# Fetching 128 of 13,312 table rows one by one from SyncE, with addresses from registers

## The chip, the cores and the metric

The kernel runs on one core of a Trainium2 chip. Its time is that of one execution on the device, in microseconds (us); the median of several runs is given. One execution is also taken by the hardware profiler, and all rows below are from that one.

## The reference

A batch of 512 examples looks up 26 embedding tables (64 floats a row), passes the looked-up rows through linear layers and layer norms, takes all pair products of the resulting 33 tokens, and ends in a small perceptron:

```python
e = jnp.stack([tbl_0[ids[:, 0]], ..., tbl_25[ids[:, 25]]], axis=1)      # 512 x 26 x 64
x = layer_norm(dense_t @ Wd.T, gd, bd)                                  # the dense token
y = layer_norm(jnp.einsum('bnd,ed->bne', e, Ws), gs, bs)
y = jnp.einsum('bne,pn->bep', y, Wsi)                                   # 26 rows become 32 tokens
y = jnp.swapaxes(layer_norm(y, gsi, bsi), 1, 2)
T = jnp.concatenate([x[:, None, :], y], axis=1)                         # 33 tokens of 128
Zflat = jnp.einsum('bnd,bmd->bnm', T, T)[:, TRIL_I, TRIL_J]
z = layer_norm(Zflat @ Wl.T, gl, bl) * mask                             # 384 features in use
h = jnp.concatenate([z, dense_t], axis=1)
h = jnp.maximum(h @ W_top1 + b_top1, 0.0)
h = jnp.maximum(h @ W_top2 + b_top2, 0.0)
return h @ W_top3
```

Everything is float32. All tables lie behind each other in one DRAM array `in_table`, so a lookup is one row of 256 bytes at (start of its table) + (id).

## The kernel before

The batch is cut into four tiles (t = 0 to 3) of 128 examples. The 128 x 26 = 3,328 rows of a tile lie in SBUF as 13 groups (`GROUPS`) of two halves of 128 rows, one row on each partition: `rows[:, g, half, :]`. The groups are worked on in four chunks (m = 0 to 3) of 4, 3, 3 and 3 groups (`PAIRS`).

- **GpSimd** adds the table starts to the ids once (L297) and then does nothing but the 104 gathers of L310: each fetches 128 rows by an indirect DMA (one half of one group). All tiles use the same 13 places in `rows`, so before a chunk of a later tile it waits until the TensorE products that read those places are through (`mix_done`).
- **TensorE** (L316 on, written out by hand as a list of steps) transposes the rows of a chunk as soon as its gathers have landed (`transpose_rows`, L378, waits for `gathered[m]`), multiplies them with `quad` (L387) to get each row's variance, then mixes the scaled rows over the tables (`mix_tables`, L396), widens them to tokens (L409), takes the token products (L432), and for the features of the tile before it runs the interaction layer (L459), L476, L486 and L554. In its queue `top2(1)` (L486) stands just ahead of `transpose_rows(3, 3)`, and `top3(1)` (L554), `mix_tables(3, 2)` (L396) and `quad_rows(3, 3)` (L387) stand just behind it.
- **ScalarE** copies between PSUM and SBUF (`rows_t` L701, `mix` L706), applies the layer of L827 whose result `top3` reads, and takes square roots. **VectorE** does the row products and sums, scales the rows in place (L1140, which `mix_tables` waits for), and the tokens.
- **SyncE** starts the loads of weights and inputs (L272 to L282), waits for the first chunk's gathers, starts the five loads of `w1` and `w2` (L286, L288), and then waits for the outputs to store them (L290).

The order on each engine is the order in which the functions are called; there is no scheduler.

Of the kernel before, what the change touches and what calls it, by code (L numbers as in the profile page):

```python
# [7 lines left out]
N_SP = 26  # L8
D_SP = 64
E = 128  # L10
# [6 lines left out]
P = 128  # L17
# [4 lines left out]
TILES = BATCH // P  # L22
HALF = P // 2
GROUPS = HALF * N_SP // P
CHUNKS = 4
# [4 lines left out]
PAIRS = [list(range(0 if m == 0 else LAST_OF[m - 1] + 1, LAST_OF[m] + 1)) for m in range(CHUNKS)]  # L30
# [29 lines left out]


def dlrm_tower(nc, table, ids, first, setup_a, setup_b, w_pairs, w_dense_token, w_top1, w_top1_dense, w_top2,
               dense, w_dense, bias2, bias_s, out):
    F32, I32 = mybir.dt.float32, mybir.dt.int32
    ALU, ACT, AX = mybir.AluOpType, mybir.ActivationFunctionType, mybir.AxisListType
    HT = H1 // P
# [2 lines left out]
    with ctx:  # L69
        def sb(name, shape, dt=F32):  # L70
            return ctx.enter_context(nc.sbuf_tensor(name, shape, dt))

        def bank(name, cols=512):
            return ctx.enter_context(nc.psum_tensor(name, [P, cols], F32))
# [1 line left out]

        ids_sb = sb("ids_sb", [P, TILES + 1, 2 * GROUPS], I32)
        idx = sb("idx", [P, TILES, 2 * GROUPS], I32)
        rows = sb("rows", [P, GROUPS, 2, D_SP])
        F = sb("first_sb", [P, first.shape[1]])  # L80
        A = sb("setup_a_sb", [P, setup_a.shape[1]])
        B = sb("setup_b_sb", [P, setup_b.shape[1]])
# [2 lines left out]
        def part(of, at, n):  # L85
            at[0] += n
            return of[:, at[0] - n:at[0]]
# [7 lines left out]
        ident = part(A, a_at, P)  # L95
# [82 lines left out]
        p_mix = bank("p_mix")  # L178
# [6 lines left out]
        def sems(*names):  # L185
            return [ctx.enter_context(nc.semaphore(name)) for name in names]

        ids_in, first_in, a_in, b_in, wp_in, w1_in, w1_d_in, w2_in, wd_in, dn_in, b2_in, bs_in, last_ready, mix_last_out = sems(
            "ids_in", "first_in", "a_in", "b_in", "wp_in", "w1_in", "w1_d_in", "w2_in", "wd_in", "dn_in", "b2_in", "bs_in", "last_ready", "mix_last_out")
        ones_made, dve_step, idx_made = sems("ones_made", "dve_step", "idx_made")  # L190


# [12 lines left out]
        gathered = sems(*[f"gathered{m}" for m in range(CHUNKS)])  # L205
# [33 lines left out]
        def n(t, m=0):  # L239

            return CHUNKS * t + m + 1

        def free_after(eng, sem, count):

            if count > 0:
                eng.wait_ge(sem, count)
# [17 lines left out]
        def chunk_cols(g, m):  # L264

            lo = max(FIRST_EX[g], EX * m)
            hi = min((P * g + P - 1) // N_SP, EX * m + EX - 1) + 1
            return (lo - EX * m) * PROJ, (hi - EX * m) * PROJ, lo - FIRST_EX[g], hi - FIRST_EX[g]

        @block.sync  # L270
        def _(sp):
            sp.dma_start(ids_sb[:, :, :], ids).then_inc(ids_in, 16)  # L272
            sp.dma_start(F[:, :], first).then_inc(first_in, 16)
            sp.dma_start(wd[:, :, :], w_dense).then_inc(wd_in, 16)
            sp.dma_start(dn[:, :, :], dense).then_inc(dn_in, 16)
            sp.dma_start(A[:, :], setup_a).then_inc(a_in, 16)
            sp.dma_start(w1_d[:, :, :], w_top1_dense).then_inc(w1_d_in, 16)
            sp.dma_start(b2_row[:, :], bias2).then_inc(b2_in, 16)
            sp.dma_start(ws_last[D_SP:D_SP + 1, :], bias_s).then_inc(bs_in, 16)
            sp.dma_start(B[:, :], setup_b).then_inc(b_in, 16)  # L280
            sp.dma_start(wp[:, :, :], w_pairs).then_inc(wp_in, 16)
            sp.dma_start(wx[:, :], w_dense_token).then_inc(wp_in, 16)  # L282

            sp.wait_ge(gathered[0], 32 * len(PAIRS[0]))
            for k in range(3):
                sp.dma_start(w1[:, k, :], w_top1[:, k, :]).then_inc(w1_in, 16)  # L286
            for k in range(HT // 2):
                sp.dma_start(w2[:, 2 * k:2 * k + 2, :], w_top2[:, 2 * k:2 * k + 2, :]).then_inc(w2_in, 16)  # L288
            sp.wait_ge(out_put, TILES)
            sp.dma_start(out, y_sb[:, :]).then_inc(stored, 16)  # L290
            sp.wait_ge(stored, 16)


        @block.gpsimd
        def _(pool):
            pool.wait_ge(ids_in, 16)
            pool.tensor_tensor(idx[:, :, :], ids_sb[:, 0:TILES, :],  # L297
                               ids_sb[:, TILES:TILES + 1, :].broadcast_to([P, TILES, 2 * GROUPS]), ALU.add)\
                .then_inc(idx_made, 1)
            pool.wait_ge(idx_made, 1)  # L300

            for t in range(TILES):
                for m in range(CHUNKS):
                    if t:

                        pool.wait_ge(mix_done, n(t - 1, min(m + 1, CHUNKS - 1)))
                    for g in PAIRS[m]:
                        for half in range(2):
                            c = half * GROUPS + g
                            pool.indirect_dma_start(  # L310
                                out=rows[:, g, half, :], out_offset=None, in_=table,
                                in_offset=bass.IndirectOffsetOnAxis(ap=idx[:, t, c:c + 1], axis=0))\
                                .then_inc(gathered[m], 16)

# [2 lines left out]
        def _(pe):  # L317
# [10 lines left out]
            for k in range(2):  # L328
                mm = pe.matmul(p_a[:, :], wd[:, k, :], dn[:, k, :], start=(k == 0), stop=(k == 1))
# [43 lines left out]
            def transpose_rows(t, m):  # L373

                free_after(pe, rt_out, n(t, m) - 1)
                pe.wait_ge(gathered[m], 32 * len(PAIRS[m]) * (t + 1))
                for i, g in enumerate(PAIRS[m]):
                    mm = pe.transpose(p_rt[:, i * P:(i + 1) * P],  # L378
                                      rows[:, g, :, :].rearrange("p h d -> p (h d)"), ident)
                mm.then_inc(rt_done, 1)  # L380

            def quad_rows(t, m):

                pe.wait_ge(rt_out, n(t, m))
                free_after(pe, prod_done, n(t, m) - 1)
                for i in range(len(PAIRS[m])):
                    mm = pe.matmul(p_q[:, i * P:(i + 1) * P], rows_t[:, i, :], quad[:, :], start=True, stop=True)  # L387
                mm.then_inc(q_done, 1)

            def mix_tables(t, m):  # L390

                pe.wait_ge(rows_scaled, n(t, m))
                free_after(pe, mix_out, n(t, m) - 1)
                for i, g in enumerate(NEEDS[m]):
                    lo, hi, j0, j1 = chunk_cols(g, m)
                    mm = pe.matmul(p_mix[:, lo:hi], rows[:, g, :, :].rearrange("p h d -> p (h d)"),  # L396
                                   proj[:, g, j0:j1, :], start=(i == 0), stop=(i == len(NEEDS[m]) - 1),
                                   skip_group_check=True)
                mm.then_inc(mix_done, 1)
# [36 lines left out]
            def turn_features(t):  # L436

                to, to_b, _, _ = places(t)
                pe.wait_ge(zb_made, t + 1)
                if t == 0:  # L440
                    pe.wait_ge(wf_ready, 1)
                if to is p_a:
                    free_after(pe, out_put, t)
                pe.transpose(to_b[0:EXTRA, 0:P], zb[:, 0:EXTRA], ident)

                pe.matmul(to_b[0:1, 0:P], ones[:, 0:1], xt[:, t * P:(t + 1) * P], start=True, stop=True)
                for c in range(PAIR_CHUNKS):
                    mm = pe.transpose(to[:, c * P:(c + 1) * P], zp[:, c * P:(c + 1) * P], ident)
                mm.then_inc(zt_done, 1)
# [563 lines left out]
        def _(dve):  # L1013
# [103 lines left out]

            def row_products(t, m):

                k, g0 = len(PAIRS[m]), PAIRS[m][0]  # L1120
                dve.wait_ge(q_done, n(t, m))
                free_after(dve, q_red, n(t, m) - 1)
                dve.tensor_tensor(prod[:, 0:k, :, :], p_q[:, 0:k * P].rearrange("p (g h d) -> p g h d", h=2, d=D_SP),  # L1123
                                  rows[:, g0:g0 + k, :, :], ALU.mult).then_inc(prod_done, 1)
# [7 lines left out]

            def scale_rows(t, m):

                k, g0 = len(PAIRS[m]), PAIRS[m][0]
                here = rows[:, g0:g0 + k, :, :]
                dve.wait_ge(q_rooted, n(t, m))
                dve.reciprocal(q_inv[:, 0:k, :], q_std[:, 0:k, :]).then_inc(q_inverted, 1)
                dve.wait_ge(q_inverted, n(t, m))
                dve.tensor_tensor(here, here, q_inv[:, 0:k, :].unsqueeze(3).broadcast_to([P, k, 2, D_SP]),  # L1140
                                  ALU.mult).then_inc(rows_scaled, 1)
# [309 lines left out]
```

## Time and profile before

| | |
|---|---|
| median of 3 runs | 176.59 us (175.39 to 176.62) |
| profiled execution | 175.36 us |
| its span, first to last instruction | 173.6 us |
| mean granted TensorE clock | 0.951 |
| TensorE busy | 146.9 us (85%) |
| VectorE, ScalarE, GpSimd busy | 116.1, 96.4, 101.3 us |
| packets on GpSimd's queue, on SyncE's | 3328, 1926 |

Busy time is what the engine's own instructions take. DMA-issuing instructions of SyncE are not counted as busy and show only in its queue's timeline (SPq). The GpSimd gathers (DMA_INDIRECT) are counted. A row of the chain of waits names what the end hung on at that point; a row of the waits names what an engine stood idle for.

### The profile page before, as it was taken

The page shows a single profiled execution, that of the slowest core. Times are in us where ns is not written, and L with a number is a line of the kernel's source. Part 1 is how long each engine was busy: PE and PEld are TensorE (multiplying, and loading weights), DVE is VectorE, ACT ScalarE, POOL GpSimd, SP SyncE. Part 2 cuts the span into 40 slices and gives each one's busy share as a digit, 9 for nine tenths or more (in the row PEclk, how much of TensorE's full clock was granted, in tenths as well). Part 3 has the DMA queues.
Part 4 walks back from the last instruction along what each step waited for, and adds up shares of the span by engine and source line. Part 5 has one row for each costly group of instructions (what it writes and reads, how often), then busy time and mean ns, then how long its engine had stood idle before and what let it go on. Part 6 is the DMA issues. An engine that isn't in the chain of part 4 may idle for free.

```text
span 173.6 us, 4665 instructions
## 1 busy us (share of the span) xinstructions
PE 146.9 (85%) x1868; PEld 116.9 (67%) x1868; DVE 116.1 (67%) x228; ACT 96.4 (56%) x217; POOL 101.3 (58%) x109
## 2 busy tenths in 40 slices
PE   0799859879589976682999999979899999998994
PEld 1444355559185754652989978769788777878992
DVE  1289897666837888946069989646789866663450
ACT  3024127666538588783549578674766778432141
POOL 3777777777777777777777777777777100000000
PEclk9999987997969999996599999999999999999999
DMA  5993811111111111111111111111111000000000
GB/s 124 330 376 58 301 29 30 25 34 23 30 28 32 27 29 24 26 30 23 33 27 30 29 28 29 24 26 34 23 30 26 15 4 0 6 6 0 0 4 0
DMA packets 5276, 8.48 MB, mean 49 GB/s; under 512 B 1891, under 2 KB 2277, under 8 KB 5126
## 3 DMA queue, kind: packets, MB, share of 16 engines
q0 software_dynamic: 3328, 3.41, 10.3%
q1 hardware_dynamic: 1926, 4.76, 8.2%
q8 instruction: 15, 0.25, 0.6%
q14 instruction: 7, 0.06, 0.1%
HBM read 8.17 MB, written 0.00 MB: 47 GB/s over the span
## 4 chain that ended last, share of the span: by engine, by line
POOL 57%; issue 19%; PE 17%; DMA 2%; DVE 2%; ACT 1%; POOLq 1%; DVEq 0%; ACTq 0%
POOL rows L310 57%; PE p_a L459 2%; PE p_q L527 2%; PE p_mix L396 2%; DMA rows<-in_table,idx 1%; PE p_y L512 1%; PE p_b L486 1%; PE p_rt L545 1%; DMA ids_sb<-in_ids 1%; PE p_g L432 1%; DVE zb L1170 1%; POOLq L69 1%; PE p_a L554 1%; PE p_y L409 1%; PE p_a L461 1%
## 5 line engine op out<-in xcount | busy, mean ns | idle before, releaser
L310 POOL DMA_INDIRECT rows<-in_table,idx x104 | 100.7, 968 | 31.7 <-issue 31.4
L1147 DVE TENSOR_REDUCE y_var<-sq 128x16 f32<-128x512 f32 x32 | 20.6, 678 | 8.9 <-ACT sq L749 8.6
L396 PE MATMUL p_mix<-proj,rows 128*128 128x192 f32 (+4 forms) x128 | 24.2, 341 | 0.0
L396 PEld LDWEIGHTS p_mix<-proj,rows 128*128 128x128 f32 x128 | 22.5, 220 | 0.7 <-DVE rows L1140 0.6
L378 PE MATMUL p_rt<-setup_a_sb,rows 128*128 128x128 f32 x52 | 9.9, 308 | 14.2 <-DMA rows<-in_table,idx 14.2
L409 PE MATMUL p_y<-mix,ws_g 64*128 64x256 f32 x120 | 19.5, 413 | 1.8 <-ACT p_y L720 1.6
L749 ACT ACTIVATE sq<-p_y 128x512 f32<-128x512 f32 x30 | 16.5, 591 | 6.4 <-PE p_y L409 6.4
L1161 DVE TENSOR_TENSOR tok<-p_y,y_inv 128x512 f32<-128x512 f32 x30 | 19.6, 685 | 0.4
L378 PEld LDWEIGHTS p_rt<-setup_a_sb,rows 128*128 128x128 f32 x52 | 6.2, 154 | 20.1 <-issue 19.4
L720 ACT ACTIVATE p_y<-seed 128x512 f32<-128x512 f32 x30 | 17.4, 599 | 2.0 <-DVE tok L1161 1.9
L387 PE MATMUL p_q<-quad,rows_t 128*128 128x128 f32 x104 | 15.9, 295 | 0.6 <-ACT rows_t L701 0.6
L701 ACT ACTIVATE rows_t<-p_rt 128x384 f32<-128x384 f32 (+1 forms) x16 | 8.3, 516 | 14.4 <-PE p_rt L378 14.4
L1123 DVE TENSOR_TENSOR prod<-p_q,rows 128x384 f32<-128x384 f32 (+1 forms) x16 | 9.4, 585 | 9.8 <-PE p_q L387 9.8
L409 PEld LDWEIGHTS p_y<-mix,ws_g 64*128 64x128 f32 x120 | 12.2, 193 | 5.0 <-issue 1.8
L387 PEld LDWEIGHTS p_q<-quad,rows_t 128*128 128x128 f32 x104 | 14.4, 209 | 1.6 <-ACT rows_t L701 0.8
L432 PE MATMUL p_g<-tok 128*32 128x34 f32 x1024 | 14.1, 202 | 0.9 <-DVE tok L1161 0.5
L432 PEld LDWEIGHTS p_g<-tok 128*32 128x32 f32 x1024 | 11.5, 112 | 3.8 <-issue 1.2
L459 PE MATMUL p_a<-zt,wp 128*128 128x128 f32 x96 | 13.3, 281 | 0.6 <-ACT wp L772 0.6
L459 PEld LDWEIGHTS p_a<-zt,wp 128*128 128x128 f32 x96 | 12.0, 194 | 1.6 <-ACT zt L796 0.9
L706 ACT ACTIVATE mix<-p_mix 128x512 f32<-128x512 f32 x15 | 8.9, 591 | 7.4 <-PE p_mix L396 7.3
L1154 DVE RECIPROCAL y_inv<-y_std 128x32 f32<-128x32 f32 x16 | 5.6, 348 | 8.8 <-ACT y_std L755 8.3
L733 ACT ACTIVATE grams<-p_g 128x272 f32<-128x272 f32 x16 | 10.2, 637 | 2.1 <-PE p_g L432 2.0
(171 smaller groups left out, 224.5 us busy)
## 6 DMA issues: line engine op xcount, KB each, us to landing
rows<-in_table,idx POOLq DMA_INDIRECT x104
w<-in_w_top SPq DMA_DIRECT2D x5, 256.0 KB, 4.2
wp<-in_w_pairs SPq DMA_DIRECT2D x1, 1024.0 KB, 8.7
dn<-in_dense SPq DMA_DIRECT2D x1, 512.0 KB, 4.7
w_d<-in_w_top_dense SPq DMA_DIRECT2D x1, 512.0 KB, 7.5
setup_b_sb<-in_setup_b SPq DMA_DIRECT2D x1, 479.0 KB, 7.9
setup_a_sb<-in_setup_a SPq DMA_DIRECT2D x1, 439.0 KB, 6.7
first_sb<-in_first SPq DMA_DIRECT2D x1, 145.0 KB, 2.6
```

The source lines that it names most:

```text
L310: pool.indirect_dma_start(out=rows[:, g, half, :], out_offset=None, in_=table, in_offset=bass.IndirectOffsetOnAxis(ap=idx[:, t, c:c + 1], ...
L378: mm = pe.transpose(p_rt[:, i * P:(i + 1) * P], rows[:, g, :, :].rearrange("p h d -> p (h d)"), ident)
L387: mm = pe.matmul(p_q[:, i * P:(i + 1) * P], rows_t[:, i, :], quad[:, :], start=True, stop=True)
L396: mm = pe.matmul(p_mix[:, lo:hi], rows[:, g, :, :].rearrange("p h d -> p (h d)"), proj[:, g, j0:j1, :], start=(i == 0), stop=(i == len(NEE ...
L409: mm = pe.matmul(y_half(t, m, half)[:, lo:lo + COLS // 2], ws_g[d, :], mix[d, lo:lo + COLS // 2], start=False, stop=True, skip_group_check ...
L432: mm = pe.matmul(p_g[32 * j:32 * j + 32, s * GRAM:(s + 1) * GRAM], tok[:, m % 2, b, 2:GRAM], tok[:, m % 2, b, :], start=True, stop=True)
L459: pe.matmul(to[:, o * P:(o + 1) * P], wp[:, c, o * P:(o + 1) * P], zt[:, c, :], start=(c == 0), stop=False)
L720: act.activation(y_half(t, m, half).rearrange("p (b q) -> p b q", q=PROJ), seed[:, :].unsqueeze(1).broadcast_to([P, EX, PROJ]), ACT.Copy). ...
L733: act.activation(grams[:, :, m * SLOTS:(m + 1) * SLOTS].rearrange("p c s -> p s c"), p_g[:, 0:SLOTS * GRAM].rearrange("p (s c) -> p s c", ...
L749: act.activation(sq[:, half * COLS:(half + 1) * COLS], y_half(t, m, half), ACT.Square, scale=float(PROJ) ** -0.5).then_inc(y_squared, 1)
L1147: dve.tensor_reduce(y_var[:, half * EX:(half + 1) * EX], sq[:, half * COLS:(half + 1) * COLS].rearrange("p (b q) -> p b q", q=PROJ), AX.X, ...
L1161: dve.tensor_tensor(tok[:, m % 2, b, 2:GRAM], y_half(t, m, half).rearrange("p (b q) -> p b q", q=PROJ), y_inv[:, b].unsqueeze(2).broadcast ...
```

## The change

The very last gather (tile 3, group 12, second half: 128 rows) is taken from GpSimd's list. SyncE fetches these 128 rows instead, one by one: after the weight loads it waits for a small array of the 128 ids (`own_sb`, on one partition, loaded by a new DMA, second in SyncE's queue), and for each id loads it into a register, adds the table's start, and starts a DMA of one row to its partition. TensorE's `transpose_rows(3, 3)` waits for these DMAs too (`own_landed`, 16 x 128). Beside this, the three groups of chunk 3 have places of their own in `rows` for the last tile (`slot`), so `rows` has 16 places, and GpSimd's wait for `mix_done` before the last chunk is gone.

```diff
-        rows = sb("rows", [P, GROUPS, 2, D_SP])
+        rows = sb("rows", [P, GROUPS + len(PAIRS[CHUNKS - 1]), 2, D_SP])
+        own_sb = sb("own_sb", [1, P], I32)
...
+        def slot(t, g):
+
+            return g + len(PAIRS[CHUNKS - 1]) if t == TILES - 1 and g in PAIRS[CHUNKS - 1] else g
...
             sp.dma_start(ids_sb[:, :, :], ids).then_inc(ids_in, 16)
+            sp.dma_start(own_sb[:, :], own_ids).then_inc(own_in, 16)
             sp.dma_start(F[:, :], first).then_inc(first_in, 16)
...
                 sp.dma_start(w2[:, 2 * k:2 * k + 2, :], w_top2[:, 2 * k:2 * k + 2, :]).then_inc(w2_in, 16)
+            sp.wait_ge(own_in, 16)
+            g = GROUPS - 1
+            for p in range(P):
+                f = (P * g + p) % N_SP
+                v = sp.value_load(own_sb[0:1, p:p + 1])
+                sp.dma_start(rows[p:p + 1, slot(TILES - 1, g), 1, :], table[bass.ds(v + starts[f], 1), :])\
+                    .then_inc(own_landed, 16)
             sp.wait_ge(out_put, TILES)
...
-                    if t:
+                    if t and (t, m) != (TILES - 1, CHUNKS - 1):
                         pool.wait_ge(mix_done, n(t - 1, min(m + 1, CHUNKS - 1)))
                     for g in PAIRS[m]:
-                        for half in range(2):
+                        for half in range(1 if (t, g) == (TILES - 1, GROUPS - 1) else 2):
                             c = half * GROUPS + g
                             pool.indirect_dma_start(
-                                out=rows[:, g, half, :], out_offset=None, in_=table,
+                                out=rows[:, slot(t, g), half, :], out_offset=None, in_=table,
...
-                pe.wait_ge(gathered[m], 32 * len(PAIRS[m]) * (t + 1))
+                if (t, m) == (TILES - 1, CHUNKS - 1):
+                    pe.wait_ge(own_landed, 16 * P)
+                    pe.wait_ge(gathered[m], 32 * len(PAIRS[m]) * (t + 1) - 16)
+                else:
+                    pe.wait_ge(gathered[m], 32 * len(PAIRS[m]) * (t + 1))
...
+    own_ids = np.ascontiguousarray(x["ids"].reshape(TILES, 2, GROUPS, P)[TILES - 1, 1, GROUPS - 1][None, :]).astype(np.int32)
```

The other edits put `slot(t, g)` where `g` stood in the readers of `rows` (L378, L396 and, on VectorE, the row products and the scaling).

On SyncE, the end of the queue before:

```order
L282 DMA wx<-in_w_dense_token 32x512
L286 DMA w<-in_w_top 128x512 [waits gathered0]
L286 DMA w<-in_w_top 128x512 x2
L288 DMA w<-in_w_top 128x512 x2
L290 DMA out_y<-y_sb 1x512 [waits out_put]
L69 UNCONDITIONAL_BRANCH [waits stored]
```

and now (the three rows of L299 and L300 come 128 times; ISA is the address arithmetic in registers, three operations in one instruction):

```order
L288 DMA wx<-in_w_dense_token 32x512
L292 DMA w<-in_w_top 128x512 [waits gathered0]
L292 DMA w<-in_w_top 128x512 x2
L294 DMA w<-in_w_top 128x512 x2
L299 TENSOR_LOAD own_sb [waits own_in]
L300 ISA
L300 DMA rows<-in_table 1x64
...
L303 DMA out_y<-y_sb 1x512 [waits out_put]
```

SyncE had five DMA issues and a long wait there; it now has 384 instructions more between the last weight load and that wait.

On TensorE, around the transposes of the last chunk, before:

```order
L486 MATMUL p_b<-h,w 128x128 [waits h1_out]
L486 MATMUL p_b<-h,w 128x128 x7
L378 MATMUL p_rt<-setup_a_sb,rows 128x128 [waits gathered3,rt_out]
L378 MATMUL p_rt<-setup_a_sb,rows 128x128 x2
L554 MATMUL p_a<-h,setup_b_sb 1x128 [waits h2_out]
L554 MATMUL p_a<-h,setup_b_sb 1x128
L396 MATMUL p_mix<-proj,rows 128x96 [waits mix_out,rows_scaled]
```

and now, with the new line numbers:

```order
L503 MATMUL p_b<-h,w 128x128 [waits h1_out]
L503 MATMUL p_b<-h,w 128x128 x7
L395 MATMUL p_rt<-setup_a_sb,rows 128x128 [waits gathered3,own_landed,rt_out]
L395 MATMUL p_rt<-setup_a_sb,rows 128x128 x2
L571 MATMUL p_a<-h,setup_b_sb 1x128 [waits h2_out]
L571 MATMUL p_a<-h,setup_b_sb 1x128
L413 MATMUL p_mix<-proj,rows 128x96 [waits mix_out,rows_scaled]
```

Nothing is moved on TensorE; one wait (`own_landed`) is added.

## Rows read from the trace of the kernel before

**Rows 1.** The page's chain that ended last: shares of the span, by engine, by line.
```profile
POOL 57%; issue 19%; PE 17%; DMA 2%; DVE 2%; ACT 1%; POOLq 1%; DVEq 0%; ACTq 0%
```

**Rows 2.** Waits of TensorE: engine line, releaser, us in total, times, longest.
```profile
PE p_rt L378 <- DMA rows<-in_table,idx: 14.2, 9, 3.2
```

**Rows 3.** GpSimd's gathers: duration ns min/median/max; below, its idle time before them.
```profile
L310 POOL DMA_INDIRECT rows<-in_table,idx x104: 940/944/1562, 3.3 to 134.4; - x104
...
  issue: 31.4, 103
  POOL idx L297: 0.3, 1
```

**Rows 4.** The chain's end of the gathers, in order of time: start, us, what.
```profile
133.16 0.94 POOL rows L310
134.10 0.30 issue
134.41 2.42 DMA rows<-in_table,idx
136.83 0.14 issue
```

**Rows 5.** Timeline, all engines, 112 to 140 us: start, us, instructions, [idle before, releaser].
```profile
114.52 0.63 PE L378 MATMUL p_rt<-setup_a_sb,rows 128*128 128x128 f32 x4 [1.20 <-DMA rows<-in_table,idx]
...
134.59 2.05 PE L486 MATMUL p_b<-h,w 128*128 128x128 f32 x16
...
136.71 0.60 ACT L827 ACTIVATE h<-p_b,setup_b_sb 128x128 f32<-128x128 f32 x2
136.97 0.52 PE L378 MATMUL p_rt<-setup_a_sb,rows 128*128 128x128 f32 x3 [0.33 <-DMA rows<-in_table,idx]
137.19 0.56 DVE L1140 TENSOR_TENSOR rows<-rows,q_inv 128x384 f32<-128x384 f32 x1
137.42 0.30 PEld L554 LDWEIGHTS p_a<-h,setup_b_sb 128*1 128x1 f32 x4 [0.17 <-ACT h L827]
137.94 1.17 PEld L396 LDWEIGHTS p_mix<-proj,rows 128*128 128x128 f32 x8 [0.23 <-DVE rows L1140]
138.05 0.27 ACT L863 ACTIVATE y_sb<-p_a 1x128 f32<-1x128 f32 x1 [0.53 <-PE p_a L554]
138.22 0.46 ACT L701 ACTIVATE rows_t<-p_rt 128x384 f32<-128x384 f32 x1
```

**Rows 6.** Busy time in two stretches: us, PE, PEld, DVE, ACT, POOL busy (instructions), PEclk, DMA share, GB/s.
```profile
100.00:136.80 36.80, 34.02 (x556) 29.54 (x554) 27.77 (x50) 25.53 (x59) 27.12 (x28) 1.00 0.15 28
137.00:173.60 36.60, 33.17 (x429) 28.52 (x429) 19.31 (x37) 16.21 (x42) 0.00 (x0) 1.00 0.01 2
```

**Rows 7.** SyncE's queue: start, us, DMA issues.
```profile
0.74 0.38 SPq L272 DMA_DIRECT2D ids_sb<-in_ids  x1
...
3.06 0.43 SPq L277 DMA_DIRECT2D w_d<-in_w_top_dense  x1
3.53 0.33 SPq L278 DMA_DIRECT2D b_row<-in_bias  x1
3.92 0.30 SPq L279 DMA_DIRECT2D ws_last<-in_bias_s  x1
4.26 0.36 SPq L280 DMA_DIRECT2D setup_b_sb<-in_setup_b  x1
...
17.13 0.91 SPq L288 DMA_DIRECT2D w<-in_w_top  x2
172.01 0.26 SPq L290 DMA_DIRECT2D out_y<-y_sb  x1
```

**Rows 8.** Timeline of GpSimd's start, and of three gathers.
```profile
2.60 0.38 POOL L297 TENSOR_TENSOR idx<-ids_sb 128x104 int32<-128x104 int32 x1 [2.16 <-DMA ids_sb<-in_ids]
3.26 1.09 POOL L310 DMA_INDIRECT rows<-in_table,idx  x1 [0.28 <-POOL idx L297]
4.66 0.94 POOL L310 DMA_INDIRECT rows<-in_table,idx  x1 [0.30 <-issue]
...
16.08 1.09 POOL L310 DMA_INDIRECT rows<-in_table,idx  x1 [0.30 <-issue]
```

**Rows 9.** Timeline of the two first transposes on TensorE, tile 0.
```profile
15.84 0.42 PEld L378 LDWEIGHTS p_rt<-setup_a_sb,rows 128*128 128x128 f32 x4 [0.76 <-DMA rows<-in_table,idx]
...
23.48 0.52 PE L378 MATMUL p_rt<-setup_a_sb,rows 128*128 128x128 f32 x3 [2.65 <-DMA rows<-in_table,idx]
```

More of the change, by code:

```diff
@@ L62, in dlrm_tower @@
 def dlrm_tower(nc, table, ids, first, setup_a, setup_b, w_pairs, w_dense_token, w_top1, w_top1_dense, w_top2,
-               dense, w_dense, bias2, bias_s, out):
+               dense, w_dense, bias2, bias_s, own_ids, starts, out):
     F32, I32 = mybir.dt.float32, mybir.dt.int32
@@ L186, in sems @@
             return [ctx.enter_context(nc.semaphore(name)) for name in names]
-        ids_in, first_in, a_in, b_in, wp_in, w1_in, w1_d_in, w2_in, wd_in, dn_in, b2_in, bs_in, last_ready, mix_last_out = sems(
-            "ids_in", "first_in", "a_in", "b_in", "wp_in", "w1_in", "w1_d_in", "w2_in", "wd_in", "dn_in", "b2_in", "bs_in", "last_ready", "mix_last_out")
+        ids_in, first_in, a_in, b_in, wp_in, w1_in, w1_d_in, w2_in, wd_in, dn_in, b2_in, bs_in, own_in, own_landed, last_ready, mix_last_out = sems(
+            "ids_in", "first_in", "a_in", "b_in", "wp_in", "w1_in", "w1_d_in", "w2_in", "wd_in", "dn_in", "b2_in", "bs_in", "own_in", "own_landed", "last_ready", "mix_last_out")
         ones_made, dve_step, idx_made = sems("ones_made", "dve_step", "idx_made")
@@ L375, in transpose_rows @@
                 free_after(pe, rt_out, n(t, m) - 1)
-                pe.wait_ge(gathered[m], 32 * len(PAIRS[m]) * (t + 1))
+                if (t, m) == (TILES - 1, CHUNKS - 1):
[3 more added lines that the diff above has]
+                    pe.wait_ge(gathered[m], 32 * len(PAIRS[m]) * (t + 1))
                 for i, g in enumerate(PAIRS[m]):
                     mm = pe.transpose(p_rt[:, i * P:(i + 1) * P],
-                                      rows[:, g, :, :].rearrange("p h d -> p (h d)"), ident)
+                                      rows[:, slot(t, g), :, :].rearrange("p h d -> p (h d)"), ident)
                 mm.then_inc(rt_done, 1)
@@ L395, in mix_tables @@
                     lo, hi, j0, j1 = chunk_cols(g, m)
-                    mm = pe.matmul(p_mix[:, lo:hi], rows[:, g, :, :].rearrange("p h d -> p (h d)"),
+                    mm = pe.matmul(p_mix[:, lo:hi], rows[:, slot(t, g), :, :].rearrange("p h d -> p (h d)"),
                                    proj[:, g, j0:j1, :], start=(i == 0), stop=(i == len(NEEDS[m]) - 1),
@@ L1118, in row_products @@
             def row_products(t, m):
-                k, g0 = len(PAIRS[m]), PAIRS[m][0]
+                k, g0 = len(PAIRS[m]), slot(t, PAIRS[m][0])
                 dve.wait_ge(q_done, n(t, m))
@@ L1133, in scale_rows @@
             def scale_rows(t, m):
-                k, g0 = len(PAIRS[m]), PAIRS[m][0]
+                k, g0 = len(PAIRS[m]), slot(t, PAIRS[m][0])
                 here = rows[:, g0:g0 + k, :, :]
@@ L1438 @@
               "bias2": np.asarray(x["b_top2"], np.float32).reshape(1, H2),
-              "bias_s": np.asarray(x["L0_rec_bs"], np.float32).reshape(1, E)}
+              "bias_s": np.asarray(x["L0_rec_bs"], np.float32).reshape(1, E), "own_ids": own_ids}
     arrays = {f"in_{k}": np.ascontiguousarray(v) for k, v in arrays.items()}
@@ L1444 @@
     out = nc.dram_tensor("out_y", (1, BATCH), mybir.dt.float32, kind="ExternalOutput").ap()
-    dlrm_tower(nc, *args, out)
+    dlrm_tower(nc, *args, [int(v) for v in starts] + [table.shape[0]], out)
     r = run_bass_kernel_spmd(nc, [arrays], core_ids=[0])
```

## The prediction

> **What bounds the kernel now.** I read the chain of waits first. 57% of it are GpSimd's gathers and 19% the gaps between them ("issue") [rows 1]: up to 136.8 us the chain is one gather behind the other. TensorE waited nine times for gathers, 14.2 us in all [rows 2]. The gathers never wait for anything but themselves: 103 gaps sum to 31.4 us, 0.30 us each, beside a median of 944 ns, so one costs 1.25 us [rows 3]. The last starts at 134.41 us and has landed at 136.83 [rows 4].
>
> By the share of that chain each gather less would give 1.25 us. The second thing to read is where TensorE stands when the last one lands, and that says otherwise. Its last wait of size for a gather is 1.20 us at 114.52. From there it catches up with its own work: ahead of the last transposes it was in L486 until 134.59 + 2.05 = 136.64 and then idle for 0.33 us [rows 5]. From 100 to 136.8 us it is busy 34.0 of 36.8 us, and behind it 33.2 of 36.6, at full clock in both [rows 6]. So near its end the chain of gathers is hardly the later of two chains that run side by side.
>
> **The change, part by part.**
>
> *One gather less on GpSimd.* The last gather is now the one of 133.16 us [rows 4], so the gathered rows land at about 136.83 - 1.25 = 135.58. TensorE cannot take them before 136.64, so the transposes gain 0.33 us at most. Do the steps behind them gain it too? L554 started at 137.42, and its weight load was released by ScalarE's L827, which ended at 136.71 + 0.60 = 137.31. L396 started at 137.94, released by VectorE's L1140, which ended at 137.19 + 0.56 = 137.75 [rows 5]. Neither comes from the last gather. The one reader of the transposes is ScalarE's L701 at 138.22, and it stands behind L863, which waited for L554 [rows 5]. The 0.33 us thus goes into a longer idle time ahead of L554: what is late next is L827. The gain is between 0 (all of it is lost there) and 0.33 us (the idle times named are an artefact of modelled matmul ends); I take 0.1, nearer to the rows of L554 and L396.
>
> *GpSimd's wait before the last chunk, and the places of their own.* Since no gap of the 103 is longer for a semaphore [rows 3], taking the wait away is worth 0. The new places change no instruction's size.
>
> *One small DMA more at SyncE's start.* It delays everything behind it by one issue of one partition: 0.34 to 0.39 us from start to start [rows 7]. The ids go ahead of it, so GpSimd is not delayed. The set-up work that is delayed had 0.76 us to spare at the first transposes, and 2.65 us at the second [rows 9]; later waits (1.20 us at 114.52 [rows 5]) would take up any rest. Worth 0. If that cover were gone it would cost its 0.39 us.
>
> *128 rows on SyncE.* This is the one that decides. SyncE is free from 17.13 + 0.91 = 18.04 us [rows 7]; nothing else is queued behind the rows but the store of the output, at 172. Only `transpose_rows(3, 3)` waits for them, and behind it all of TensorE's queue. Time is from 18.04 to 136.83, where the gathers land now. A landing takes 1.48 us after the end of the issue: the ids were issued by 0.74 + 0.38 = 1.12 and used at 2.60 [rows 7, 8]. So (136.83 - 1.48 - 18.04) / 128 = **0.916 us for a row** is the point from which it hurts. A row is three instructions and three gaps:
> - the DMA issue: one-partition issues took 0.33, 0.30 and 0.26 us, the longest of 128 partitions 0.43 [rows 7]. I take 0.32, bounds 0.26 and 0.43;
> - the gaps: 0.04 to 0.06 each (3.92 + 0.30 to 4.26; 3.53 + 0.33 to 3.92 [rows 7]): 0.12 for three, at most 0.18;
> - the address arithmetic, three register operations in one instruction: no row shows one. At least a gap, 0.04, at most the shortest whole issue, 0.26; I take 0.10;
> - the load of a register from SBUF: no row shows one. At least a gap, 0.04; at most the whole round trip of a DMA to memory, 2.60 - 0.74 = 1.86 [rows 7, 8]. I take 0.30, since the nearest rows are trips between a sequencer and what lies on the chip: 0.28 us from the end of L297 to the gather that waits for it, 0.30 between gathers [rows 3, 8].
>
> Sum: 0.32 + 0.12 + 0.10 + 0.30 = 0.84 us for a row, 107.5 us for 128, the last issued at 125.6 and landed at 127.0 us: 9.8 us to spare. Bounds: 0.46 a row (landed at 78 us), and 2.73 a row (landed at 369 us, the kernel longer by 232). The load may cost up to 0.916 - 0.54 = 0.38 us before anything shows.
>
> The Trainium skill (DMA: Bandwidth & Descriptors, "Latency and other measured facts") puts the floor of a `tensor_load` at about 600 ns. By it, a row would be 1.14 us. It speaks against this change; no row here shows one. The same skill (Runtime: NRT & Kernel Launch, "Instruction fetch mechanics") states about 200 ns for each register loaded from DRAM, by which a row would be 0.74 us and all would land by 114 us.
>
> *What the rows do to the gathers.* 128 transfers of 256 bytes beside a DMA share of 0.15 [rows 6] are one hundredth of the 13,312 rows that the gathers bring. Gathers that GpSimd started while SyncE was issuing took 0.94 us (4.66) and 1.09 us (16.08) [rows 8]. Worth 0; at most 0.15 us for each of some 86 gathers (107.5 / 1.25), which would make GpSimd's chain, and the end with it, 13 us later.
>
> **Sum.** -0.1 + 0 + 0 + 0: the profiled execution would go from 175.36 to 175.3 us. It lies 1.23 us under the median of 176.59, at the lower of the values seen (175.39, 176.59, 176.62); against the median the forecast is 176.59 - 0.1 = **176.5 us**, no change. Less than 1% (1.8 us) can't be told from no change here.
>
> **The rivals.**
> 1. *The register load is dearer than 0.38 us, SyncE is late, TensorE waits for it* (ends slower). Place: the wait of `transpose_rows(3, 3)`. It decides from 0.916 us a row on, and each 0.01 us above costs 1.3 us, since TensorE behind it is busy to the end [rows 6] and can't catch up. At 0.45 us a load (0.99 a row): 18.04 + 126.7 + 1.5 = 146.2, 9.4 us late: 186.0. For it: the margin is 0.08 us a row and two of four terms have no row. Against it: the nearest rows leave room. Chance of a load between 0.38 and 0.55: 0.12.
> 2. *The load costs twice my nearest row, 0.60 us or more.* 1.14 a row: 18.04 + 145.9 + 1.5 = 165.4, 28.6 us late: 205 us. Chance 0.08. This is what the Trainium skill's floor (same page and section) gives.
> 3. *SyncE's issues slow GpSimd's gathers,* as the one of 16.08 us may have been: 0.15 us each gives 176.6 + 13 = 190 us. Against it the gather at 4.66, with issues on both sides of it. Chance 0.04.
> 4. *The whole 1.25 us reaches the end,* the waits named behind the transposes being no real ones: 175.3 us. Against it TensorE's L486 until 136.64. Chance 0.03; inside 1% as well.
> 5. *Something gives more than one gather's 1.25 us.* Nothing in the profile does. Chance 0.02.
>
> **The numbers.** The forecast has 0.71, rivals 1 to 5 have 0.12, 0.08, 0.04, 0.03 and 0.02. Within 1%: the forecast, rival 4, and 0.01 of rival 1 (just over the point): 0.75. Slower: 0.11 + 0.08 + 0.04 = 0.23. Faster: 0.02. The range begins at 175.0: the lowest run, 175.39, less 0.33. Upward it has to take in part of rival 1, to leave out no more than 0.2: it ends at that rival's 186.0 us, which leaves out half of it (0.06), rival 2 and most of rival 3 (0.03), and below rival 5: 0.19. The forecast's own range is 175.0 to 177.
>
> **What would show it.** In SyncE's queue: 128 triples from 18.4 us on, 0.84 us apart, the last at about 126. If they are more than 0.916 apart, the release of the last transposes is a DMA of `rows` from SyncE, and the waits of TensorE show one long one there. GpSimd: 103 gathers, 0.30 us between them, the last starting at 133.2. TensorE: the last transposes at 136.7, straight behind L486's work, with idle time ahead of L554 and L396 larger by 0.3 us and their starts where they were. The first transposes at 15.84 still. A spacing of the triples above 0.92 us, or gathers over 1.0 us while SyncE issues, would make the prediction wrong.

## The result and the profile after

The changed kernel takes **184.73 us** (median of 4 runs, 184.28 to 184.86) against 176.45 us for the kernel before in the same session (median of 4, 175.39 to 176.62). The ratio is 1.048 (95% interval 1.045 to 1.052): 8.3 us slower, where no change was forecast. The time lies inside the stated range only because that range had been stretched up to rival 1's 186.0 us; rival 1 is what happened, and the forecast of 176.5 us is missed by 8.2.

| | before | after |
|---|---|---|
| profiled execution | 175.36 us | 184.86 us |
| span | 173.6 us | 183.0 us |
| mean granted TensorE clock | 0.951 | 0.944 |
| packets on SyncE's queue | 1926 | 2184 |
| GpSimd's gathers | 104 | 103 |

The first view to read is TensorE's timeline near its end (after; start, us, instructions, [idle before, releaser]), which answers to [rows 5]:

```profile
114.85 0.63 PE L395 MATMUL p_rt<-setup_a_sb,rows 128*128 128x128 f32 x4
...
135.17 2.05 PE L503 MATMUL p_b<-h,w 128*128 128x128 f32 x16
144.46 0.87 PE L395 MATMUL p_rt<-setup_a_sb,rows 128*128 128x128 f32 x3 [7.23 <-issue]
145.26 1.01 PE L571 MATMUL p_a<-h,setup_b_sb 128*1 128x128 f32 x4
146.20 2.50 PE L413 MATMUL p_mix<-proj,rows 128*128 128x96 f32 x8
...
150.38 0.77 PE L449 MATMUL p_g<-tok 128*32 128x34 f32 x64
```

In the before trace the last two of these rows are

```profile
137.94 1.36 PE L396 MATMUL p_mix<-proj,rows 128*128 128x96 f32 x8
...
140.91 0.77 PE L432 MATMUL p_g<-tok 128*32 128x34 f32 x64
```

The last transposes start at 144.46 us, where they started at 136.97. TensorE stands idle for 7.23 us ahead of them. The releaser is given as "issue": this profile names none. GpSimd can hardly be it, for its last gather ended ten microseconds before (after, GpSimd's timeline, which answers to the gathers of [rows 4]):

```profile
133.52 1.13 POOL L323 DMA_INDIRECT rows<-in_table,idx  x1 [0.30 <-issue]
```

SyncE's one-row fetches by instruction (after; duration ns min/median/max, first and last start in us) show what ran until then; nothing in the profile before answers to the first three:

```profile
L299 SPq TENSOR_LOAD <-own_sb x128: 464/487/683, 17.4 to 142.5; - x128
L300 SPq FUSED_REGOPS  x128: 42/46/55, 17.9 to 143.0; - x128
L300 SPq MOVE rows<-in_table x128: 29/29/37, 18.0 to 143.1; - x128
L300 SPq DMA_DIRECT2D rows<-in_table x128: 257/265/313, 18.1 to 143.2; - x128
```

From the first load to the last there are 127 rows in 142.5 - 17.4 = 125.1 us: **0.985 us a row**. Of this the load is 0.487, the arithmetic 0.046, a MOVE 0.029, the DMA's issue 0.265; the rest, 0.158, is four gaps. There are four instructions to a row and not three: the MOVE stands in neither the section on the change nor the prediction. The last issue ended at 143.4, and TensorE went on at 144.46.

So the transposes start 144.46 - 136.97 = 7.5 us later. Of this, 6.9 us are more idle time (7.23 where there was 0.33), and 0.6 us is that the work ahead of the wait was later too (L503 starts at 135.17, before 134.59). This 0.6 us costs nothing of its own: SyncE's end sets the start of the transposes, and with L503 earlier the wait would only be longer. In the six other kernels below in which SyncE feeds the last chunk, that step starts between 134.50 and 136.87.

The span is 9.4 us longer, so some 2 us are still missing. The busy time by stretch (after; us, PE, PEld, DVE, ACT, POOL, PEclk, DMA share, GB/s) shows more:

```profile
137.20:144.40 7.20, 0.02 (x1) 0.00 (x0) 3.00 (x7) 0.90 (x4) 0.00 (x0) 0.83 0.00 0
144.40:149.30 4.90, 4.84 (x22) 3.93 (x22) 0.00 (x0) 1.20 (x4) 0.00 (x0) 0.56 0.00 0
149.30:183.00 33.70, 30.33 (x410) 26.16 (x407) 16.65 (x30) 14.40 (x37) 0.00 (x0) 1.00 0.01 2
```

Behind the idle time the granted clock was 0.56 on average for 4.9 us, most of it at 0.50, the lower of its two levels (1.2 GHz where full is 2.4). L413 took 2.50 us; in the before trace the same eight matmuls took 1.36. From the start of the transposes to that of L449, the token products, it was 144.46 to 150.38, 5.92 us, where the kernel before needed 136.97 to 140.91, 3.94: 1.98 us lost. The two, 7.5 + 2.0 = 9.5, are the whole difference of the profiled executions (184.86 - 175.36). The medians differ by 8.3, since the profiled execution before lies 1.1 us below its median.

### The profile page after: what moved, and what is told of

The parts are those of the page before. It is cut to its first block, busy times and chain, and to the rows that moved or that the text cites. A ratio compares the mean times of both kernels' runs of the same rounds, so it can differ in the third digit from the quotient of the medians.

```text
span 183.0 us, 5179 instructions
## 1 busy us (share of the span) xinstructions
PE 148.6 (81%) x1868; PEld 118.8 (65%) x1868; DVE 116.6 (64%) x228; ACT 95.9 (52%) x217; POOL 100.7 (55%) x108
## 3 DMA queue, kind: packets, MB, share of 16 engines
q1 hardware_dynamic: 2184, 4.80, 7.6%
## 4 chain that ended last, share of the span: by engine, by line
POOL 41%; PE 35%; issue 18%; DMA 2%; DVE 1%; ACT 1%; DVEq 0%; ACTq 0%
POOL rows L323 41%; PE p_mix L413 5%; PE p_a L476 4%; PE p_b L503 3%; PE p_y L426 3%; PE p_g L449 2%; PE p_q L404 2%; PE p_rt L395 2%; PE p_a L493 2%; PE p_q L544 1%; DMA rows<-in_table,idx 1%; PE p_a L571 1%; PE p_y L529 1%; DMA ids_sb<-in_ids 1%; PE p_a L478 1%
## 5 line engine op out<-in xcount | busy, mean ns | idle before, releaser
L323 POOL DMA_INDIRECT rows<-in_table,idx x103 | 100.1, 972 | 31.4 <-issue 31.1
L413 PE MATMUL p_mix<-proj,rows 128*128 128x192 f32 (+4 forms) x128 | 25.6, 355 | 0.0
L413 PEld LDWEIGHTS p_mix<-proj,rows 128*128 128x128 f32 x128 | 24.0, 232 | 0.8 <-issue 0.4
L737 ACT ACTIVATE p_y<-seed 128x512 f32<-128x512 f32 x30 | 17.4, 601 | 1.7 <-DVE tok L1178 1.5
L404 PEld LDWEIGHTS p_q<-quad,rows_t 128*128 128x128 f32 x104 | 15.1, 218 | 1.6 <-ACT rows_t L718 0.8
L449 PE MATMUL p_g<-tok 128*32 128x34 f32 x1024 | 13.6, 200 | 0.1
L449 PEld LDWEIGHTS p_g<-tok 128*32 128x32 f32 x1024 | 11.4, 109 | 2.7 <-issue 0.9
```

The costliest lines, as they stand in the source:

```text
L323: pool.indirect_dma_start(out=rows[:, slot(t, g), half, :], out_offset=None, in_=table, in_offset=bass.IndirectOffsetOnAxis(ap=idx[:, t, c ...
L413: mm = pe.matmul(p_mix[:, lo:hi], rows[:, slot(t, g), :, :].rearrange("p h d -> p (h d)"), proj[:, g, j0:j1, :], start=(i == 0), stop=(i = ...
L449: mm = pe.matmul(p_g[32 * j:32 * j + 32, s * GRAM:(s + 1) * GRAM], tok[:, m % 2, b, 2:GRAM], tok[:, m % 2, b, :], start=True, stop=True)
L737: act.activation(y_half(t, m, half).rearrange("p (b q) -> p b q", q=PROJ), seed[:, :].unsqueeze(1).broadcast_to([P, EX, PROJ]), ACT.Copy). ...
```

## The experiments

Theory A, as the experiments below call it: a row costs 0.985 us on SyncE, half of it the register load; the queue ends after TensorE is ready, and TensorE waits; the clock adds the price of the idle time; one gather less at that place gives nothing. The rivals are that the row transfers slow the gathers, that the new wait or the places cost something, and that a gather less is worth its 1.25 us. All ratios are to the kernel before on the same chip in the same session.

**One block: what the rest of the change does by itself.**

```diff
-            for p in range(P):
-                f = (P * g + p) % N_SP
-                v = sp.value_load(own_sb[0:1, p:p + 1])
-                sp.dma_start(rows[p:p + 1, slot(TILES - 1, g), 1, :], table[bass.ds(v + starts[f], 1), :])\
-                    .then_inc(own_landed, 16)
+            sp.dma_start(rows[:, slot(TILES - 1, g), 1, :], table[0:P, :]).then_inc(own_landed, 16)
...
-                    pe.wait_ge(own_landed, 16 * P)
+                    pe.wait_ge(own_landed, 16)
```

> SyncE fetches the 128 rows in one DMA of a fixed block of the table instead of one by one (so these 128 rows hold other data than asked for); all else is as in the changed kernel. It shows what one gather less on GpSimd is worth by itself. Theory A (the loss is SyncE's 0.985 us a row and nothing else; one gather less gives 0 to 0.33 us): the time is that of the kernel before, 0 to 0.4 us less, 176.1 to 176.5 us against 176.45. Rival B (the places of their own, the added wait or the gather's removal cost something themselves): over 177. Rival C (a gather less is worth its 1.25 us): 175.2.

Measured: 176.13 us (12 runs) against 176.07, ratio 1.000 (0.997 to 1.004). One gather less, the places, the added wait and the small DMA at the start are together worth nothing. TensorE's timeline (one_block) shows where the gather's gain goes:

```profile
134.50 2.05 PE L499 MATMUL p_b<-h,w 128*128 128x128 f32 x16
136.39 0.49 PE L391 MATMUL p_rt<-setup_a_sb,rows 128*128 128x128 f32 x3
137.28 0.60 PE L567 MATMUL p_a<-h,setup_b_sb 128*1 128x128 f32 x4 [0.40 <-ACT h L840]
137.81 1.36 PE L409 MATMUL p_mix<-proj,rows 128*128 128x96 f32 x8
```

The transposes follow L499 with no idle time, and the 0.40 us now stand ahead of L567, released by ScalarE's layer.

**Fixed rows: 128 one-row DMAs without loads.**

```diff
-                v = sp.value_load(own_sb[0:1, p:p + 1])
-                sp.dma_start(rows[p:p + 1, slot(TILES - 1, g), 1, :], table[bass.ds(v + starts[f], 1), :])\
+                sp.dma_start(rows[p:p + 1, slot(TILES - 1, g), 1, :], table[starts[f] + p:starts[f] + p + 1, :])\
```

> 128 one-row DMAs from SyncE as in the changed kernel, but with constant addresses: no register load, no arithmetic (the rows are others than asked for). Theory A: a row costs 0.265 us of issue and one gap, 0.31 us, so the last is issued at 18.0 + 39.7 = 57.7 us, nobody waits, and the time is the kernel before's, within 0.4 us. Rival D (one-row transfers beside the gathers slow the gathers): gathers over 0.95 us in the median, or gaps over 0.30, between 18 and 58 us, and the time above 177 us.

Measured: 175.85 us (10 runs) against 176.07, ratio 0.9995 (0.997 to 1.002). The issues (fixed_rows, SyncE's queue):

```profile
L299 SPq DMA_DIRECT2D rows<-in_table x128: 227/252/313, 17.2 to 55.1; - x128
```

0.298 us a row. The transfers themselves, three times as dense as in the changed kernel, cost nothing: the 103 gathers took 99.7 us in all, 944 ns in the median, against 100.1 and 944 in the changed kernel. Rival D fell. So 0.69 of the 0.985 us goes with the address: loading it into a register, the arithmetic, the MOVE and their gaps.

**Nine rows, and four rows, ahead of SyncE's own wait.** SyncE stands idle until the first gathers have landed; here the loop's first rows go there (the diff is of early9; early4 has 4 in place of 9). `own_row(p)` is the body of the old loop, made a function.

```diff
+            g = GROUPS - 1
+
+            def own_row(p):
...
+            sp.wait_ge(own_in, 16)
+            for p in range(9):
+                own_row(p)
             sp.wait_ge(gathered[0], 32 * len(PAIRS[0]))
...
-            sp.wait_ge(own_in, 16)
-            g = GROUPS - 1
-            for p in range(P):
...
+            for p in range(9, P):
+                own_row(p)
```

> The first 9 of the 128 rows are fetched before SyncE's wait for the first gathers (it stood idle there for 9.1 us), the other 119 after the w1 and w2 loads. Nothing is left out. Theory A: 9 x 0.985 = 8.9 us of the queue move into idle time, the last row lands at 144.3 - 8.9 = 135.4 us, ahead of the 136.6 to 137.2 at which TensorE is ready: no wait, and the time of the kernel before less 0 to 0.4 us, 176.1 to 176.5. Rival E (SyncE's rows cost through something else than their end, e.g. by what they do to the gathers): no better than 184.7, or over 178.

> As early9, with 4 rows ahead of the wait in place of 9; nothing is left out. Theory A (SyncE's end decides, at 0.985 us a row): the last row is there 3.9 us earlier than in the changed kernel, TensorE's wait falls from 7.2 to 3.3 us, and the time to 184.7 - 3.9 = 180.8 us; with a shorter idle time the granted clock may fall less or not at all behind it, which gives up to 1.9 us more, down to 178.9. Rival H (the rows' place in time does not matter, what counts is that there are 128 of them): 184.7, or 176 as early9.

Nine rows: 176.56 us (12 runs) against 176.07, ratio 1.003 (1.000 to 1.006). TensorE did not wait for SyncE's rows: in its timeline (early9) the transposes follow L509 at once.

```profile
136.87 2.05 PE L509 MATMUL p_b<-h,w 128*128 128x128 f32 x16
138.75 0.49 PE L401 MATMUL p_rt<-setup_a_sb,rows 128*128 128x128 f32 x3
```

Moving 9 of 128 rows by some nine microseconds of queue time takes away 7.8 of the 8.3 us. The 0.5 us that the median is above the kernel before is at the edge of its interval, and above what was expected. The profiled run, 1.0 us above that median, has GpSimd's gathers at 101.9 us in all in place of 100.1. The rows fetched beside the start-up loads do little of this: GpSimd's eleventh gather, behind them, starts at 16.70 us (16.47 in the changed kernel). The rest comes after it (the last gather starts at 135.44 against 133.52), some of it at single gathers of 1.1 to 1.3 us; such gathers stand in the kernel before too. What the 0.5 us of the median is stays open.

Four rows: 181.95 us (4 runs) against 176.51, ratio 1.028 (1.023 to 1.034), above the 178.9 to 180.8 expected. The wait did shrink as it should, from 7.2 to 3.9 us (3.3 expected; L509 was done a little earlier), but the time behind it (early4, TensorE's timeline, then the stretches) did not:

```profile
140.73 0.87 PE L401 MATMUL p_rt<-setup_a_sb,rows 128*128 128x128 f32 x3 [3.86 <-issue]
141.53 1.01 PE L577 MATMUL p_a<-h,setup_b_sb 128*1 128x128 f32 x4
142.48 2.50 PE L419 MATMUL p_mix<-proj,rows 128*128 128x96 f32 x8
144.77 1.49 PE L410 MATMUL p_q<-quad,rows_t 128*128 128x128 f32 x6
...
147.43 0.77 PE L455 MATMUL p_g<-tok 128*32 128x34 f32 x64
```

```profile
136.90:139.90 3.00, 0.00 (x0) 0.00 (x0) 2.94 (x7) 0.85 (x4) 0.00 (x0) 1.00 0.00 0
139.90:140.70 0.80, 0.00 (x0) 0.00 (x1) 0.00 (x0) 0.00 (x0) 0.00 (x0) 0.50 0.00 0
140.70:146.70 6.00, 5.97 (x24) 4.47 (x24) 0.40 (x1) 2.32 (x6) 0.00 (x0) 0.50 0.00 0
```

The clock was 0.50 for the 6.0 us of work behind an idle time of 3.9 us. From the transposes to the next L455 it took 140.73 to 147.43, 6.70 us, 2.76 more than the kernel before. So a shorter wait was paid with a larger loss of clock; the two together are 3.9 - 0.3 + 2.8 = 6.3 us in this profile. The expectation had it the other way round. Rival H, by which only the number of rows counts, fell. The changed kernel, cut at the same points of the clock, shows why:

```profile
141.90:144.40 2.50, 0.00 (x0) 0.00 (x0) 0.00 (x0) 0.00 (x0) 0.00 (x0) 0.50 0.00 0
144.40:148.70 4.30, 4.25 (x16) 3.34 (x17) 0.00 (x0) 0.64 (x2) 0.00 (x0) 0.50 0.00 0
```

In both kernels the clock fell while TensorE stood idle and came back only when it had worked for some microseconds. In the changed kernel 2.5 us of the time at 0.50 lay in the idle time, where they cost nothing, and 4.3 us in work. In early4 the clock fell shortly before the rows came: 0.8 us lay in the idle time and 6.0 us in work. This is one profiled execution of each.

**Keeping TensorE busy while it waits.**

```diff
                 if (t, m) == (TILES - 1, CHUNKS - 1):
+                    for _ in range(28):
+                        pe.matmul(p_rt[:, 0:P], ones[:, :], ones[:, :], start=True, stop=True)
                     pe.wait_ge(own_landed, 16 * P)
```

> The changed kernel with 28 more matmuls of 128x128 on TensorE (their results are overwritten) in the time in which it waits for SyncE's rows. Theory A with the clock: the 7.2 us of idle time let the granted clock fall to 0.56 for the next 4.9 us, which cost some 1.9 us (L413 took 2.50 instead of 1.36 us, L395 0.87 instead of 0.52, L571 1.01 instead of 0.60): with TensorE busy the clock stays at 1.00 and the time is 1.5 to 2.0 us less than the changed kernel's 184.7, about 182.9. Rival: those steps were slow for another reason and the time stays at 184.7 or more.

Measured: 183.02 us (4 runs, 182.70 to 183.47), 1.7 us below the changed kernel's 184.73 (184.28 to 184.86). These are two sessions: the ratio to the kernel before is 1.040 (1.035 to 1.046), where the changed kernel had 1.048 (1.045 to 1.052). The intervals touch, so the size of the gain is read from the trace. The timeline (busy_wait), and the stretch that stood at 0.56:

```profile
136.97 6.42 PE L391 MATMUL p_rt<-ones 128*128 128x128 f32 x56
144.31 0.55 PE L397 MATMUL p_rt<-setup_a_sb,rows 128*128 128x128 f32 x3 [0.93 <-DMA rows<-in_table]
144.79 0.60 PE L573 MATMUL p_a<-h,setup_b_sb 128*1 128x128 f32 x4
145.32 1.36 PE L415 MATMUL p_mix<-proj,rows 128*128 128x96 f32 x8
```

```profile
144.40:149.30 4.90, 4.90 (x94) 3.81 (x96) 1.48 (x4) 3.12 (x9) 0.00 (x0) 1.00 0.00 0
```

L415 takes 1.36 us again and the clock is 1.00. From the transposes to the token products it is 144.31 to 148.29, 3.98 us, where the changed kernel took 5.92: 1.9 us. The rest of the wait now also has a named releaser: the DMA of `rows` from `in_table`, without `idx`, which is SyncE's. The page's chain that ended last, 57% GpSimd's before [rows 1], is SyncE's queue (SPq) in this kernel:

```profile
SPq 60%; PE 16%; issue 13%; POOL 4%; DMA 3%; DVE 2%; ACT 1%; DVEq 0%; ACTq 0%
```

The loads (L299) are 35% of the span in it, the other three instructions (L300) 24%.

**Eight ids to a load.**

```diff
-            for p in range(P):
-                f = (P * g + p) % N_SP
-                v = sp.value_load(own_sb[0:1, p:p + 1])
-                sp.dma_start(rows[p:p + 1, slot(TILES - 1, g), 1, :], table[bass.ds(v + starts[f], 1), :])\
-                    .then_inc(own_landed, 16)
+            for p0 in range(0, P, 8):
+                _, vs = nc.values_load_multi_w_load_instructions(own_sb[0:1, p0:p0 + 8], engines=[mybir.EngineType.SP], ...)
+                for p, v in enumerate(vs, p0):
+                    f = (P * g + p) % N_SP
+                    sp.dma_start(rows[p:p + 1, slot(TILES - 1, g), 1, :], table[bass.ds(v + starts[f], 1), :])\
+                        .then_inc(own_landed, 16)
```

> Nothing is left out. One TENSOR_LOAD brings eight ids into eight registers, so there are 16 loads in place of 128. Theory A (most of a row's 0.985 us is the fixed cost of a load, 0.487 us): what is left of a row is 0.046 + 0.029 + 0.265 and three gaps of 0.04, 0.46 us; with an eighth of a load of 0.5 to 1.9 us a row costs 0.52 to 0.70 us, the last row is there by 85 to 108 us, TensorE does not wait, and the time is that of the kernel before less 0 to 0.4 us. Rival F (a load costs 0.49 us for each register, however many it brings): 0.95 us a row, the last at 140 us and landed at 141: about 180 us.

Measured: 176.17 us (12 runs) against 176.18, ratio 1.0005 (0.998 to 1.003). The loads and the issues (multi8):

```profile
L298 SPq TENSOR_LOAD <-own_sb x16: 722/781/820, 17.5 to 81.5; - x16
...
L301 SPq DMA_DIRECT2D rows<-in_table x128: 224/225/314, 18.4 to 85.4; - x128
```

A load of eight takes 0.781 us, so 0.042 for each register beyond the first, and a row costs 67.0 / 127 = 0.53 us. The rows are all issued at 85.6 us, 50 us ahead of need. The loss is gone, and there is still no gain. Rival F (0.49 us for each register) fell.

**The same gather less, but where TensorE waits.** Here SyncE takes over the last gather of tile 3's *first* chunk; `slot`, the three conditions and `own_ids` name chunk 0 and its group 3. So it is at this chunk that GpSimd's wait for `mix_done` is gone, and at the last chunk it is back. First with one block of fixed rows, then with real rows and 8 or 16 ids to a load.

```diff
-            return g + len(PAIRS[CHUNKS - 1]) if t == TILES - 1 and g in PAIRS[CHUNKS - 1] else g
+            return g + GROUPS if t == TILES - 1 and g in PAIRS[0] else g
...
-            g = GROUPS - 1
+            g = PAIRS[0][-1]
...
-                    if t and (t, m) != (TILES - 1, CHUNKS - 1):
+                    if t and (t, m) != (TILES - 1, 0):
...
-                        for half in range(1 if (t, g) == (TILES - 1, GROUPS - 1) else 2):
+                        for half in range(1 if (t, g) == (TILES - 1, PAIRS[0][-1]) else 2):
...
-                if (t, m) == (TILES - 1, CHUNKS - 1):
+                if (t, m) == (TILES - 1, 0):
                     pe.wait_ge(own_landed, 16 * P)
```

> As one_block (SyncE fetches a fixed block of 128 rows in one DMA, so these rows hold other data), but in place of the last gather of tile 3's first chunk, not of its last chunk; that chunk's places are its own. Theory A (what a gather less is worth is read from TensorE's idle time at the next chunks): all later gathers come 1.25 us earlier, TensorE waited 1.20 us at 114.5 and after that is nearly always busy, so 1.0 to 1.25 us less than before, 174.9 to 175.1 against 176.07. Rival G (a gather less gives nothing wherever it stands): 176.

> Nothing is left out. SyncE fetches the 128 rows of the last gather of tile 3's first chunk, with eight ids to a load. TensorE needs them at about 112 us. Theory A: at 0.52 to 0.70 us a row they are there by 85 to 108 us and the time is that of block_first, 1.0 to 1.25 us below the kernel before. Rival F (0.95 us a row): they land at 141 us and TensorE waits 28 us: over 200 us.

> The same kernel as multi8_first once more, since its interval (0.9946 to 1.0004) touches no change. Theory A: 0.6 to 1.25 us below the kernel before, ratio 0.993 to 0.997. Rival: no change, ratio 0.999 to 1.001.

> As multi8_first, with 16 ids to a load. Theory A (a load costs 0.49 us for one register and 0.04 us for each more, from 0.487 and 0.781 us for one and eight): 1.12 us for a load of 16, 0.50 us a row against 0.525, the rows there by 82 us in place of 86; nobody waits for them, so the time is that of block_first and multi8_first, 175.0 to 175.5. Rival I (a load of 16 is out of line with that price): over 2 us a load.

| kernel | median us (12 runs each) | before, same session | ratio (95% interval) |
|---|---|---|---|
| block_first | 175.40 | 176.18 | 0.996 (0.994 to 0.999) |
| multi8_first | 175.45 | 176.18 | 0.998 (0.995 to 1.000) |
| multi8_first_again | 175.56 | 176.51 | 0.995 (0.991 to 0.998) |
| multi16_first | 175.22 | 176.51 | 0.995 (0.992 to 0.998) |

All four lie 0.7 to 1.3 us below the kernel before, 0.7 to 1.0 in three of them, a little under the 1.0 to 1.25 expected of block_first and multi8_first. Rival G, no gain wherever the gather stands, fell. In the profile of the one with the lowest median (multi16_first, SyncE's loads, then TensorE's timeline):

```profile
L298 SPq TENSOR_LOAD <-own_sb x8: 1180/1230/1243, 17.3 to 74.3; - x8
```

```profile
113.73 0.63 PE L396 MATMUL p_rt<-setup_a_sb,rows 128*128 128x128 f32 x4
...
136.39 0.52 PE L396 MATMUL p_rt<-setup_a_sb,rows 128*128 128x128 f32 x3 [0.27 <-DMA rows<-in_table,idx]
```

The transposes that stood at 114.52 with 1.20 us of idle time [rows 5] start at 113.73 with none. Those of the last chunk start at 136.39, 0.6 us earlier than before, and wait for GpSimd again, 0.27 us. So both chains have moved, but by less than a gather: the last gather starts at 133.85 us, 0.56 and not 1.25 us earlier. In this profile GpSimd was 0.7 us behind the kernel before already at its 21st gather (30.16 against 29.43), long before the one taken away; one gather had taken 2.22 us, where the longest of the kernel before took 1.56. Single gathers of 2.2 to 2.6 us at about 22 us stand in seven of the twelve profiles, the changed kernel's (2.61) among them, with one-row fetches and without; what makes them is not shown. A load of 16 took 1.230 us and not the 1.12 expected: 0.056 us for each register from the ninth on. With all rows fetched as asked for, multi16_first and multi8_first_again are faster than the kernel before by about half a percent, and than the changed one by about 5%; the first run of multi8_first alone would not have told it from no change.

## Why the prediction was wrong

- **A gather less gives 0 to 0.33 us, lost ahead of L554:** right. one_block gave a ratio of 1.000, with the transposes at 136.39 straight behind L499 and 0.40 us of idle time ahead of L567, released by ScalarE, as written.
- **GpSimd's wait, the places, the small DMA: 0:** right; one_block holds all three.
- **The point from which it hurts, 0.916 us a row:** right as a mechanism, and near in size. By the trace after, SyncE's first load starts at 17.4 us and not at 18.04, and the last row was there 1.0 us behind its issue at the latest, not 1.48. That puts the point at (136.97 - 1.0 - 17.4) / 128 = 0.926, and at 0.985 the start of the transposes is 7.5 us late, where the prediction's rule gives 8.8. early9, whose last row comes 8.9 us earlier, does not wait.
- **The cost of a row, 0.84 us: the step that failed,** and in it one term. The load was put at 0.30 us and measured 0.487; above 0.38, by the prediction's own margin, it hurts. The other terms came out near: issue 0.265 (0.32), arithmetic 0.046 (0.10), gaps 0.158 for four (0.12 for three), and a MOVE of 0.029 that I had not counted. Without the load they sum to 0.498, where the prediction had 0.54. With the load at its 0.487 the prediction's own sum would have been 1.03 us a row, 14 us late, and the verdict slower.
- **How that term was chosen:** by the "nearest row", a semaphore's trip of 0.28 us. That row shows another thing than a read of memory into a register, and the choice carried the forecast, since the bounds of the load (0.04 to 1.86) lay on both sides of the 0.38 that decides. The 71% on the forecast was thus not worked out of the rows. The Trainium skill's floor for a load (DMA: Bandwidth & Descriptors, "Latency and other measured facts") is about 0.6 us; the trace has 0.487, so the number differs, but it is on the side of 0.38 that this floor says. The other figure named in the prediction, 0.2 us for a register loaded from DRAM, lay on the other side.
- **Rival 1 (SyncE is late, TensorE waits):** the mechanism was right, its price incomplete. It counted the lateness alone. Measured were 7.5 us of lateness and 2.0 us of lost clock; busy_wait showed the second apart, 1.9 us in its trace. That the rival's 9.4 us for a row of 0.99 is close to the 9.5 us between the profiled executions is luck: its lateness is too large by about what the clock, which it leaves out, then took.
- **Rival 2 (a load of 0.60 us or more):** fell; the longest of the 128 loads took 0.683, the median 0.487.
- **Rival 3 (one-row DMAs slow the gathers):** fell in the changed kernel and in fixed_rows, gathers of 944 ns in the median in both, 100.1 and 99.7 us in sum. early9 leaves a rest of 0.5 us at the edge of what can be told.
- **Rival 4 (1.25 us reach the end):** fell at that place; at the first chunk, where TensorE waits, 0.7 to 1.3 us did reach the end. Rival 5 (more than that) fell too.

## What to carry to other kernels

What taking work from a queue is worth is read at its consumers: of two gathers that cost GpSimd the same 1.25 us, one was worth nothing and one about 1 us, and the idle time ahead of the consumer (0.33 and 1.20 us, with what releases the next steps) told which. When work is moved to an idle queue, its price per piece times the number of pieces has to end before the need, and a term without a row whose bounds straddle the deciding point is no ground for "no change": give both sides like weight, or make the term small, here by loading several registers at once. And a late release can cost TensorE more than the lateness: the clock fell in idle times of 3.9 and 7.2 us here, and the shorter of the two cost more by it, because less of the slow stretch fell into the idle time.

## What the runs showed of the hardware

- A register load from SBUF on SyncE took 0.487 us for one register, 0.781 for eight, 1.230 for sixteen (medians): a fixed price and, for each further one, 0.042 us up to eight and 0.056 from there to sixteen.
- One-row DMAs (256 bytes) were issued every 0.298 us with constant addresses, 128 of them, and GpSimd's gathers stayed at 944 ns in the median. The issue itself took 0.252 us with a constant address; with one from a register it took 0.265 with one id to a load and 0.225 with eight.
- TensorE's granted clock fell to 0.50 in an idle time of 3.9 us and in one of 7.2 us. Of the work behind, it stayed there for 6.0 us in the first case, which cost 2.8 us, and for 4.3 us in the second, which cost 2.0. With matmuls in the idle time it was 1.00 throughout.
